# Up steps of the first tile handled in pairs, two weight casts and one group of transposes moved, in a state-space and feed-forward kernel

## What was changed

In the first tile's up steps, the high and the low part are each made for two chunks in one operation, once both gate products are there; the four `full` buffers become slices of one tensor so that two neighbours can be read at once. Weight casts 4 and 5 move from behind up steps 2 and 3 to ahead of step 0 and behind the SiLU of step 1. `SECOND_HALF` goes from 5 to 6: TensorE runs the second half's transposes ahead of up step 6, and ScalarE and VectorE make that half's `turn2_hi` and `x_lo` behind step 5. The second tile's up steps stay single.

```diff
-        full = [sb(f"full{i}", [P, L]) for i in range(UNIT_BUFS)]
+        full_all = sb("full", [P, UNIT_BUFS, L])
+        full = [full_all[:, i, :] for i in range(UNIT_BUFS)]
...
+        def pair_of(i, cols):
+            return full_all[:, i % UNIT_BUFS:i % UNIT_BUFS + 2, cols]
...
-        SECOND_HALF = 5
-        UP_CASTS = {2: (4,), 3: (5,), 11: (6,), 12: (7,), 13: (8,), 14: (9,), 15: (10, 11)}
+        SECOND_HALF = 6
+        UP_CASTS = {11: (6,), 12: (7,), 13: (8,), 14: (9,), 15: (10, 11)}
...
+                def h0_hi_pair(t, i):                       # ScalarE
+                    if exact:
+                        return
+                    c, seq, cols = up_part(t, i)
+                    act.wait_ge(h0_done, up_no(t, i + 1))
+                    act.activation(hi(h_op[0])[:, c:c + 2, seq], pair_of(i, cols), ACT.Copy).then_inc(h0_hi, 2)
...
                 def up(t, i):
                     silu(t, i)
+                    if t.par == 0:
+                        if i == 1 and not exact:
+                            cast_w(CASTS_UP + 1)
+                        if i >= 2 and i % 2 == 0:
+                            h0_hi_pair(t, i - 2)
+                        if i == UP_STEPS[0] - 1:
+                            h0_hi_pair(t, i - 1)
+                        return
                     if i:
                         h0_hi_part(t, i - 1)
...
                 drive_copy()
                 if not exact:
+                    cast_w(CASTS_UP)
                     act.wait_ge(consts, 4)
...
+                def h0_lo_pair(t, i):                       # VectorE
+                    c, seq, cols = up_part(t, i)
+                    dve.wait_ge(h0_done if exact else h0_hi, up_no(t, i + 1))
+                    part, src, total = (slice(None), slice(c, c + 2), seq), pair_of(i, cols), lo_sum[:, i // 2:i // 2 + 1]
+                    if exact:
+                        dve.tensor_scalar(h_op[0][part], src, 1.0, None, ALU.mult).then_inc(h0_split, 2)
+                    else:
+                        dve.scalar_tensor_tensor(out=lo(h_op[0])[part], in0=src, scalar=1.0, in1=hi(h_op[0])[part],
+                                                 op0=ALU.mult, op1=ALU.subtract, accum_out=total).then_inc(h0_split, 2)
+
                 def up(t, i):
                     h0(t, i)
+                    if t.par == 0:
+                        if i >= 2 and i % 2 == 0:
+                            h0_lo_pair(t, i - 2)
+                        if i == UP_STEPS[0] - 1:
+                            h0_lo_pair(t, i - 1)
+                        return
                     if i:
                         h0_lo(t, i - 1)
```

More of the change, by code:

```diff
@@ L98, in ssm_ffn_kernel @@
         var_plus = sb("var_plus", [P, 4, J])
-        bad = sb("bad", [P, NWC + 4 * KH])
-        lo_sum = sb("lo_sum", [P, 4 * KH])
+        bad = sb("bad", [P, NWC + 3 * KH])
+        lo_sum = sb("lo_sum", [P, 3 * KH])
         bad_sum = sb("bad_sum", [P, 1])
@@ L897, in gelu_split @@
                         dve.wait_ge(g_hi, mix_no(t, n))
-                    at = 2 * KH + n
+                    at = KH + n
                     split(op, part, full[n % UNIT_BUFS][:, :], power, mix_split[layer], lo_sum[:, at:at + 1])
```

## The computation

```python
# x: [16, 512, 256]
x = x + layernorm(ssm(layernorm(x), A, B, W, b))
x = x + layernorm(ffn(layernorm(x)))

def ffn(x):                                   # 256 -> 1024 -> 1024 -> 1024 -> 256, ternary weights
    h = silu((x @ w1.T) * w1_s) * ((x @ w2.T) * w2_s)
    h = gelu((h @ h1.T) * h1_s)
    h = gelu((h @ h2.T) * h2_s)
    return (h @ w3.T) * w3_s
```

## Baseline

| what | value |
|---|---|
| time, median of 3 runs | 192.18 us (191.53 to 193.51) |
| the profiled execution, its own time | 191.61 us |
| its span, slowest core | 189.7 us |
| TensorE (PE) busy | 178.8 us, 94% |
| VectorE (DVE) busy | 129.7 us, 68% |
| ScalarE (ACT) busy | 79.3 us, 42% |
| weight cast 128x1024 on ACT (L641) | 1.05 us each |
| mean granted TensorE clock of that core | 0.986 |

### Its profile

One profiled execution on the slowest core, in us unless ns is written; L12 is line 12 of the kernel. 1 busy time (PEld: TensorE's weight loads), 2 busy tenths in 40 slices (PEclk: granted clock), 3 DMA queues, 4 the chain that ended last, 5 costly groups with the idle time before them and its releaser, 6 DMA issues.

```text
span 189.7 us, 2718 instructions; the slowest of 8 cores (188.7 to 189.7 us)
## 1 busy us (share of the span) xinstructions
PE 178.8 (94%) x997; PEld 102.8 (54%) x997; DVE 129.7 (68%) x328; ACT 79.3 (42%) x130; POOL 26.5 (14%) x75
## 2 busy tenths in 40 slices
PE   7999978999999999999999999999999999999940
PEld 7877857565456744454446555544444444445830
DVE  2788789994399869848996445468899542332890
ACT  3246389767896511134537544621211211323100
POOL 2354440021000064400000000011300000000140
PEclk9999999999999999999999999999999999999995
DMA  5998999997000000000000000000000000000012
GB/s 153 254 314 253 250 323 299 349 345 294 2 3 0 0 0 2 3 0 0 0 0 3 0 0 0 0 3 28 28 28 29 0 3 0 0 0 0 5 60 60
DMA packets 3912, 14.67 MB, mean 77 GB/s; under 512 B 563, under 2 KB 1590, under 8 KB 2486
## 3 DMA queue, kind: packets, MB, share of 16 engines
q1 hardware_dynamic: 3888, 14.44, 24.3%
q10 hardware_dynamic: 6, 0.00, 0.0%
HBM read 13.39 MB, written 1.05 MB: 76 GB/s over the span
## 4 chain that ended last, share of the span: by engine, by line
PE 83%; DVE 10%; POOL 2%; issue 2%; ACT 1%; POOLq 0%; DVEq 0%
PE ffn L427 30%; PE ffn L428 30%; PE down L541 3%; DVE stats L782 2%; PE attn L427 2%; PE down L456 2%; PE down L428 2%; PE attn L428 2%; PE down L427 2%; DVE full L867 2%; PE attn L435 2%; PE down L531 2%; PE down L532 2%; POOL rstd L377 1%; DVE h_op L799 1%
## 5 line engine op out<-in xcount | busy, mean ns | idle before, releaser
L427 PE MATMUL ffn<-h_op,w_f 128*128 128x512 f16 x224 | 84.9, 379 | 0.0
L428 PE MATMUL ffn<-h_op,w_f 128*128 128x512 f16 x224 | 84.9, 379 | 0.0
L705 ACT ACTIVATE full<-ffn,mix_scale 128x512 f32<-128x512 f32 x28 | 19.2, 687 | 69.0 <-PE ffn L428 69.0
L895 DVE TENSOR_SCALAR h_op<-full 128x512 f16<-128x512 f32 x32 | 13.6, 424 | 34.0 <-ACT full L705 33.8
L428 PEld LDWEIGHTS ffn<-h_op,w_f 128*128 128x128 f16 x224 | 21.9, 98 | 26.1
L427 PEld LDWEIGHTS ffn<-h_op,w_f 128*128 128x128 f16 x224 | 21.9, 98 | 25.9
L799 DVE SCALAR_TENSOR_TENSOR h_op<-full,h_op 128x512 f16<-128x512 f32 (+1 forms) x56 | 34.3, 613 | 1.3
L427 PE MATMUL ffn<-x_op,w_f 128*128 128x256 f16 (+1 forms) x96 | 26.5, 308 | 0.6 <-DVE x_op L799 0.6
L428 PE MATMUL ffn<-x_op,w_f 128*128 128x256 f16 (+1 forms) x96 | 26.5, 308 | 0.0
L374 POOL TENSOR_TENSOR var_plus<-mean_var,eps 128x1 f32<-128x1 f32 x26 | 5.5, 213 | 149.2 <-DVE mean_var L784 149.0
L867 DVE SCALAR_TENSOR_TENSOR full<-ffn,gate_scale,full 128x256 f32<-128x256 f32 (+1 forms) x24 | 13.7, 572 | 10.6 <-ACT full L681 10.4
(11 more groups left out here) (106 smaller groups left out, 199.7 us busy)
## 6 DMA issues: line engine op xcount, KB each, us to landing
w_f<-w_dram SPq DMA_DIRECT2D x5, 1024.0 KB, 32.6
h_op<-w_dram SPq DMA_DIRECT2D x4, 1024.0 KB, 13.3
w_spare<-w_dram SPq DMA_DIRECT2D x2, 1024.0 KB, 23.6
x_io<-x_dram SPq DMA_DIRECT2D x4, 256.0 KB, 4.7
out_dram<-x_io SPq DMA_DIRECT2D x8, 128.0 KB, 1.9
bw_sb<-bw_dram SPq DMA_DIRECT2D x2, 256.0 KB, 5.6
rows_sb<-rows_dram SPq DMA_DIRECT2D x1, 256.0 KB, 17.4
cols_sb<-cols_dram SPq DMA_DIRECT2D x1, 17.0 KB, 6.3
```

The costliest lines, as they stand in the source:

```text
L427: pe.matmul(bank, w, hi(op)[:, k, cols], start=start, stop=False)
L428: return pe.matmul(bank, w, lo(op)[:, k, cols], start=False, stop=stop)
L705: act.activation(full[n % UNIT_BUFS][:, :], mix_bank(t, n)[:, :], ACT.Gelu, scale=mix_scale[:, layer, c:c + 1]).then_inc(gelu_done, 1)
L895: dve.tensor_scalar(hi(op)[part], full[n % UNIT_BUFS][:, :], 2.0 ** power, None, ALU.mult).then_inc(g_hi, 1)
```

## Measured

Slower: a run takes 0.77% more time than it did.

The changed kernel takes 193.47 us (median of 20 runs, 192.82 to 194.78) against 192.17 us (20 runs) before: ratio 1.0077, 95% interval 1.0063 to 1.0092. The medians differ by 1.3 us; by the ratio the kernel is 1.5 us slower, 1.2 to 1.8 us by the interval. The ratios here leave out the few runs, of any kernel, that came out well above the rest (one of the 20 before took 223.89 us). The execution profiled after took 194.12 us, with a span of 192.3 us.

What follows compares the result with a forecast made beforehand. TensorE, busy for 94% of the span, was taken to bound the kernel. The head products would open about 1.0 us later, nothing later taking this back: 192.2 + 0.9 = 193.1 us, range 191.7 to 194.1.

Steps and rivals of the forecast that it cites:

- Only TensorE's gaps up to 35 us can be won or lost: TensorE, busy 94% of the span, runs almost without a gap after 35 us; only earlier gaps can be won or added.
- The gap filled at the transposes: TensorE's 0.98 us wait for the second half's normalised rows is filled, but reappears at its low part, ending about 29.9 us.
- The third gap: In the first tile's up steps, TensorE waits 0.37 us for the ninth low part, which opens the head products at 33.57 us.
- Moving the casts and the transposes helps: Transposes one up step later fill the 0.98 us wait; two 1.04 us casts leaving ScalarE's queue should also help.
- Pairs save VectorE little: On VectorE, one 512-wide operation takes 0.69 us against twice 0.35 us for single ones.
- The ring closes by the four buffers: SiLU i+2 waits for low pair i-2, that for conversion pair i-2, that for SiLU i, because of four buffers.
- One turn takes 1.77 us: SiLU about 0.46, pair conversion 0.62, low pair 0.70 us: 1.77 us for two steps where 1.50 were needed.
- The ninth low part (step 8) also waits for the eleventh gate (step 10): Ahead of the first head products, the ninth low part waits for the eleventh gate and is twice as long.
- The strongest way to end not slower: Second half's low part comes near 29 us and pairs keep up; first head products open by 33.3 us: 191.9 us.

## Afterwards

### Why the prediction was right in its direction and size, and wrong on what closes the ring

The forecast was 193.1 us in a range of 191.7 to 194.1; measured were 193.47 us, and 1.5 us slower by the ratio. The main cause is the pairing of the first tile's high and low parts in the second half of the up steps. TensorE's first partial product of the next layer (the first head product) needs the low part of step 8. In the changed kernel that part is half of a low pair, one operation of VectorE for two steps. It comes behind the paired conversion, which needs the gate of step 9, which stands behind the previous low pair on VectorE. That is a ring: the work of two steps goes once around it before the next two can go, in 1.93 us, where VectorE needed 1.5 us for two steps before. With the second half single, the previous low pair starts at 31.91 us and the low part of step 8 ends at 33.36 us; in the changed kernel they stand at 31.93 and 34.57 us. With pairs kept only for the first eight steps the kernel took 191.90 us, a ratio of 0.9992 to the kernel before; with both moves and no pairs 191.64 us, 0.9980. Against the latter the pairs delay the first head product by 1.60 us, 1.20 of them by the second half's pairs. The first head product starts 1.22 us later, counted from the first SiLU (13.62 us instead of 12.40), and 1.17 us of that are made between step 8 and that product, 4.93 us instead of 3.76.

- *Only TensorE's gaps up to 35 us can be won or lost, and nothing later takes a delay back.* Right. From the first head product to the end the cores took 155.3 to 156.0 us, before 155.3 to 156.2 us.
- *The gap filled at the transposes reappears ahead of the second half.* Right. The 0.98 us wait there is gone, the wait for the second half's low part grew from 0.61 to 1.48 us, and step 8 starts within 0.05 us of where it did. It is the moves that do this, not the pairs: without pairs the wait is 1.24 us and step 8 starts 0.12 us earlier.
- *The third gap, ahead of the first head product, is 0.37 us.* Over-read. That is the idle time on the row of a weight load. The matmul starts 0.37 us behind the one before it where 0.11 is the pace, and without pairs the stretch from step 8 to the head product shrank from 3.76 to 3.50 us: 0.26 us was to be won.
- *Moving the casts and the transposes helps.* Right, and hidden by the pairs. Without pairs the two moves win 0.4 us; with pairs they are worth 1.2 us of the first head product's time (14.85 us with the pairs alone, 13.62 with all three). Which of the two moves wins it was not tried.
- *Pairs save VectorE little.* Right. A 512-wide low pair holds VectorE 0.61 us (0.70 with its tail), two 256-wide ones 2 x 0.34 us. The Trainium skill, VectorE: DVE Perf Modes, section "The TRN2 errata — SBUF-src ops pay a fixed extra latency per instruction", says that one large tile pays the fixed cost once where small ones pay it each; the trace agrees, with 0.07 us saved per pair.
- *The ring closes by the four buffers (a SiLU waits for the low pair that reads the buffer it is to fill).* This step failed. With twice as many buffers the first head product stood at 13.63 us and the kernel took 193.50 us, as the changed one. The ring is also in the engines' order, and that alone keeps the pace: the odd step's gate stands behind the previous low pair on VectorE, the conversion pair needs both gates, the low pair needs the conversion. Two waits ended at nearly the same moment, and I had named the one that can be taken away for nothing. Both ways round take the same 1.93 us, so it is partly luck that the wrong one gave a fitting size.
- *One turn takes 1.77 us.* Mis-sized: 1.93 us. Start to start, low pair to SiLU was 0.80 us, SiLU to conversion 0.39, conversion to low pair 0.74; I had taken 0.70, 0.46 and 0.62. The two terms that end on another engine were 0.10 and 0.12 us short. From SiLU 8 to SiLU 10 the forecast had 1.8 us, measured were 1.93; from there to low pair 8 it had 1.0 us, measured were 1.13. These 0.26 us are most of the difference between the forecast delay (0.93 us by its own times, 34.5 against 33.57 us, written as 1.0 and summed as 0.9) and the measured 1.22.
- *The ninth low part (step 8) also waits for the eleventh gate (step 10).* Wrong for this kernel: that gate starts at 33.23 us and ends at 33.71, ahead of low pair 8 at 33.86, which waits for its paired conversion. With single conversions and paired low parts (192.60 us) the chain did run over that gate, but the conversion of step 9, which the pair also needs, was ready within a tenth of a microsecond of it.
- *The strongest way to end not slower* was that the second half's low part comes near 29 us and the pairs keep up. Neither held: it ended just before 29.69 us, and two steps took 1.93 us where TensorE makes them in about 1.75 (16 matmuls, 0.11 us apart).

The ratio says 1.5 us, the traces place 1.22 us. The spans of all cores on record close most of this. Their mean is 190.79 us over the changed kernel's 20 runs and 189.53 us over 19 runs of the kernel before (made later, beside the other kernels): 1.26 us. But the time is that of the slowest core, and this one lay on average 0.94 us above the mean of the eight, before 0.66 us. What widened that spread stays open. Late weight loads of single cores, as the one that made core 0 of the profiled execution 2.3 us late, widen it, but they occur in other kernels too: with twice the buffers one core's first SiLU started at 24.16 us, and in the kernel without pairs one started at 22.80 us.

A rival is that the early casts wait for their weight loads and hold up the first SiLU, which counting from that SiLU would hide. They do hold it up on some cores. In the kernel with pairs for the first eight steps only, core 4 shows it (conversion of the first half's rows, early cast, first two SiLUs):

```profile
18.44 0.60 ACT L667 ACTIVATE x_op<-attn 128x512 f16<-128x512 f32 x1
...
20.77 1.06 ACT L645 ACTIVATE w_f<-h_op 128x1024 f16<-128x1024 f32 x1 [1.25 <-DMA h_op<-w_dram]
21.73 0.82 ACT L685 ACTIVATE full<-ffn,silu_scale 128x256 f32<-128x256 f32 x2
```

The SiLU starts 3.29 us behind that conversion instead of 2.72. But it costs nothing by the first head product, which stands 15.13 us behind the conversion there and 15.07 to 15.16 us on the other seven cores. In the changed kernel's profile no core's first SiLU was held up, and on core 5 the head product comes 16.33 us behind that conversion, before 15.11 us: again 1.22 us later.

### What to carry to other kernels

Merging two small operations saves one fixed cost (0.07 us here) and makes everything that hands over between engines coarser: the consumer waits for both halves, and the next producer stands behind the double operation. Before merging, walk one turn of the ring from the consumer's operation back to itself, with start-to-start times across engines and each engine's own order, and compare it with the pace at which the bounding engine wants the results. When two waits end within a tenth of a microsecond, taking one away shows nothing; undo the change itself in one stretch, as with the single second half here.

### What the runs showed of the hardware

With the pairs but neither of the moves (195.47 us) TensorE stood idle for 2.19 us ahead of the first head product. On cores 0 to 3 and 7 its clock fell to half behind that gap (granted 0.50 from 38 to 40 us on cores 1, 2 and 7), on cores 4 to 6, with the same gap, it did not. Windows of core 0 and then core 5 (busy us and count of PE, PEld, DVE, ACT, POOL, then the granted clock, DMA share, GB/s):

```profile
34.00:36.00 2.00, 0.00 (x0) 0.00 (x0) 1.65 (x7) 1.82 (x4) 0.00 (x0) 1.00 0.98 352
36.00:38.00 2.00, 1.92 (x6) 0.70 (x7) 2.00 (x4) 0.52 (x1) 0.00 (x0) 0.59 1.02 344
38.00:40.00 2.00, 2.00 (x9) 1.00 (x8) 0.62 (x2) 0.00 (x0) 0.00 (x0) 0.56 1.01 344
40.00:42.00 2.00, 2.00 (x13) 1.11 (x12) 0.81 (x2) 1.43 (x3) 0.00 (x0) 1.00 1.03 352
```

```profile
34.00:36.00 2.00, 0.34 (x4) 0.06 (x1) 1.65 (x5) 1.46 (x5) 0.00 (x0) 1.00 1.01 348
36.00:38.00 2.00, 1.47 (x7) 0.70 (x8) 2.00 (x4) 0.97 (x2) 0.00 (x0) 1.00 0.97 328
```

At the lower level (1.2 GHz) 512-column matmuls start 0.43 us apart (36.68, 37.11 us) instead of 0.22. From the first head product to the end the five cores took 157.0 to 157.7 us, the other three 155.2 to 155.8: behind this gap the fall of the clock cost another 1.8 us, by the means of the two groups. In the changed kernel the gap there is 1.27 us, and the granted clock stayed at 1.00 on all eight cores from 24 to 42 us. The Trainium skill, TensorE: Matmul & The Clock Gate, section "What's actually happening", says that the clock goes by how busy the engine has been and knows two levels; the rows agree with both, while the cores at equal gaps differ.
